# A vision tower on one core: where ScalarE copies the turned attention output in its in-order program

### Which function is being tuned?

```python
h = _L0_tok_ref(x, ...)                       # layernorm, patches @ W.T + b, layernorm
h = h + _L0_attn_ref(_layernorm(h), ...)      # the stage of the change
h = h + _L0_ffn_ref(_layernorm(h), ...)
h = h + _L1_attn_ref(_layernorm(h), ...)
h = h + _L1_ffn_ref(_layernorm(h), ...)

def _L0_attn_ref(x, qkv_w, qkv_b, proj_w, proj_b):
    q, k, v = split(x @ qkv_w + qkv_b)        # 16 heads of 16, 64 patches of an image
    attn = softmax(q @ k.T * 16 ** -0.5)
    return (attn @ v) @ proj_w + proj_b
```

### What does the change do?

In ScalarE's list for the first stage, `o_turned` (lag 4) moves in front of `exponentials` (lag 3). The lags, the data and every other engine's list stay.

```diff
-            pipeline(act, GROUPS, G, [(store_h1, 5), (exponentials, 3), (o_turned, 4), (qk_read, 2), (p_turned, 3),
+            pipeline(act, GROUPS, G, [(store_h1, 5), (o_turned, 4), (exponentials, 3), (qk_read, 2), (p_turned, 3),
                                       (v_read, 2), (a_turned, 1)], peel=2)
```

### What does the profiler show before the change?

One profiled execution on the slowest core, in us unless ns is written; L12 is line 12 of the kernel. 1 busy time (PEld: TensorE's weight loads), 2 busy tenths in 40 slices (PEclk: granted clock), 3 DMA queues, 4 the chain that ended last, 5 costly groups with the idle time before them and its releaser, 6 DMA issues. The chain is left out here.

```text
span 1455.7 us, 31942 instructions
## 1 busy us (share of the span) xinstructions
PE 1364.5 (94%) x11002; PEld 1194.4 (82%) x11002; DVE 765.0 (53%) x2180; ACT 632.4 (43%) x1311; POOL 679.9 (47%) x902
## 2 busy tenths in 40 slices
PE   7999999994999999999999998989999999999990
PEld 6888888873787788888888887868999999999990
DVE  6778777752246775555555554653333333333330
ACT  1664565552233333333333332312655655655650
POOL 5444444431344765554444443540555555555552
PEclk9999999996999999999999999999999999999995
DMA  8532233204200211111111111263555555555557
GB/s 315 158 131 92 89 101 97 104 15 155 116 16 27 71 60 41 55 48 55 55 48 50 47 40 43 80 231 99 90 101 99 96 100 100 97 99 98 98 88 130
DMA packets 84025, 132.31 MB, mean 91 GB/s; under 512 B 12864, under 2 KB 69056, under 8 KB 82624
## 3 DMA queue, kind: packets, MB, share of 16 engines
q1 hardware_dynamic: 51984, 84.74, 18.0%
q0 software_dynamic: 27312, 41.83, 16.3%
q10 hardware_dynamic: 4608, 4.20, 0.8%
HBM read 77.75 MB, written 57.16 MB: 93 GB/s over the span
## 5 line engine op out<-in xcount | busy, mean ns | idle before, releaser
L1667 PE MATMUL ps<-fc_w 128*128 128x128 f32 x2288 | 278.9, 275 | 0.3 <-ACT fc_w L990 0.3
L1667 PEld LDWEIGHTS ps<-fc_w 128*128 128x128 f32 x2288 | 266.8, 192 | 0.5 <-ACT fc_w L990 0.5
L1392 DVE TENSOR_TENSOR uv_w<-uv_w,ps 128x256 f32<-128x256 f32 x143 | 60.2, 421 | 257.2 <-ACT uv_w L1008 257.2
L850 POOL DMA_INDIRECT out<-o_w,work x72 | 111.9, 1554 | 132.9 <-DVE o_w L1401 129.7
L1000 ACT ACTIVATE fc_w<-expert_gu 128x1024 f32 x143 | 151.2, 1057 | 38.0 <-issue 38.0
L850 POOL DMA_INDIRECT odd_out<-o_w,work x71 | 110.4, 1554 | 94.1 <-DVE o_w L1401 87.8
L832 POOL DMA_INDIRECT rows_dram<-work,to_rows x128 | 127.9, 999 | 51.2 <-issue 51.2
L1684 PE MATMUL ps<-expert_d,uv_w 128*128 x572 | 147.2, 380 | 0.1
L1549 PE MATMUL ps<-work,sh_gu 128*128 128x256 f32 x512 | 118.9, 392 | 6.2 <-DVE work L1220 6.0
L765 POOL TENSOR_TENSOR b_var<-b_mv,eps_col 128x2 f32<-128x2 f32 x48 | 9.6, 201 | 245.0 <-DVE b_mv L1143 244.8
L1549 PE MATMUL ps<-expert_d,fc_w 128*128 128x256 f32 x512 | 117.1, 388 | 2.3 <-ACT expert_d L940 2.3
(11 more groups left out here) (206 smaller groups left out, 2575.1 us busy)
## 6 DMA issues: line engine op xcount, KB each, us to landing
work<-rows_dram SPq DMA_DIRECT2D x143, 144.0 KB, 2.5
expert_gu<-in_x SPq DMA_DIRECT2D x32, 384.0 KB, 3.7
expert_gu<-in_xT SPq DMA_DIRECT2D x32, 384.0 KB, 3.1
h_dram<-work ACTq DMA_DIRECT2D x32, 128.0 KB, 1.7
work<-h_dram SPq DMA_DIRECT2D x32, 128.0 KB, 2.8
out<-work SPq DMA_DIRECT2D x32, 128.0 KB, 2.4
odd_out<-work SPq DMA_DIRECT2D x32, 128.0 KB, 2.4
expert_d<-in_expert_d SPq DMA_DIRECT2D x1, 4096.0 KB, 14.6
```

The costliest lines, as they stand in the source:

```text
L850: pool.indirect_dma_start(out if j % 2 == 0 else odd_out, bass.IndirectOffsetOnAxis(ap=xg[:, j % XG, ID:ID + 1].bitcast(I32), axis=0), y[: ...
L1392: dve.tensor_tensor(hT[:, j % G].rearrange("p k t -> p (k t)"), act_g[:, j % G, :], ps[:, b, FE:2 * FE], ALU.mult).then_inc(d_read["gu"], 1)
L1667: ins = pe.matmul(ps[:, b, c * P:(c + 1) * P], w_now[:, j % 2, k, c * P:(c + 1) * P], xgT[:, j % G, k, :], start=(k == 0), stop=(k == KD - 1))
```

### How long did it take before?

| what | before |
|---|---|
| time, median of 3 runs | 1458.12 us (1458.08 to 1460.86) |
| the profiled execution: its time / its span | 1457.48 us / 1455.7 us |
| TensorE busy over the span | 1364.5 us (94%) |
| ScalarE busy over the span | 632.4 us (43%) |
| mean granted TensorE clock | 0.974 |
| TensorE busy from 200 to 300 us (first stage, full tiles) | 100.00 of 100 us |
| TensorE busy from 300 to 400 us (end of the first stage, start of the second) | 73.86 of 100 us |

### What was predicted before the run?

TensorE was taken to pace the full steps, the change mattering only where ScalarE comes late for it. The terms 3.1 - 1.8 - 2.0 = -0.7 us gave 1457.4 us, expected between 1454.0 and 1461.6.

### What happened to the run time?

New time over old: 0.9976, so close to no change.

| what | before | after |
|---|---|---|
| time, median of 13 runs each | 1458.53 us | 1455.59 us |
| ratio after / before, 95% interval | | 0.9976 (0.9968 to 0.9983) |
| the profiled execution: its time / its span | 1457.48 / 1455.7 us | 1454.98 / 1453.2 us |
| TensorE busy | 1364.5 us | 1364.5 us |
| ScalarE busy | 632.4 us | 629.9 us |

The kernel became about 3 us faster, just beyond the 0.2% within which the forecast spoke of no change.

The account below looks back on a forecast made before the run.

Parts of the forecast that it names:

- no change that counts: Whole kernel: -0.7 us, to 1457.4 us; a time within 0.2% was given a chance of 0.58.
- faster by over 0.2%: Whole kernel: the outcome of a gain above 0.2%, given a chance of 0.22; slower had 0.20.
- A full step loses 0.12 us: Full steps: keys' read 0.16 us later, some 0.12 reaching TensorE as a stall; +3.1 us over about 26 steps.
- 0.38 - 0.25: Full step on ScalarE: exponential waits 0.38 us longer for turned outputs; 0.25 us comes back, 1.96 us of work having 2.21.
- Two steps beside the weight conversion and the two that work off the last queries win 0.45 us each: Steps where the subtraction ends late: the copy fits into the wait ahead of the exponential; four times 0.45, 1.8 us won.
- In the last exponential's step the transposes start 2.0 us earlier: Last exponential's step: `p_turn` can start at the exponential's end, not behind a projection waiting for the copy; 2.0 us won.
- The sum is -0.7 us: Whole kernel: 3.1 us lost in full steps, 1.8 and 2.0 us won in the others, giving 1457.4 us.
- If all of the slack were lost the time would be 1464 us: Strongest way to slower: no slack given back, 0.38 us lost in each of 26 steps, +9.9 - 3.8; slower had 0.20.

### Why the prediction's range held, and what it left out

The change moved ScalarE's copy of the turned attention outputs in front of the next tile's exponential. The forecast was 1457.4 us in a range of 1454.0 to 1461.6, and no change that counts; measured were 1455.59 us after 1458.53 before, ratio 0.9976 (0.9968 to 0.9983). The time lies in the range, but the gain was larger than the 0.7 us forecast, and "faster by over 0.2%" had been given only 0.22.

The main cause: the new order shortens the last steps of the first stage, which work off the last tiles, by more than it lengthens the full steps, and TensorE's clock adds to it. In the last steps ScalarE copies while it would otherwise wait for the next scores, so TensorE's projection and the transposes behind it start earlier: its wait ahead of the projection of the last exponential's step (step 34) fell from 3.75 to 0.72 us. With the new order in the last five steps alone the kernel took 1455.60 us beside 1458.30 before; with it in all the other steps alone it took 1460.06. In the profiled executions of before and after the first stage became 1.7 us shorter, from the first product for the values to the last residual (314.77 to 313.05). With TensorE kept busy by extra transposes, so that the first stage ended at the full clock in either order, the order alone gave 0.8 us (312.96 to 312.20). The other 0.9 us of that stage is, by this difference, clock, from one profiled execution of each kernel. In all three profiled executions whose last steps had the old order, without enough filling, the transposes of the attention weights in step 34 ran on the low clock (1.91, 1.67 and 1.91 us), in one of three with the new order (1.97; 1.09 in the others). That the shorter waits are what keeps the clock up there is not shown: the one that lost it had the same waits in that step as the whole change.

The second stage's start took another 0.9 us less in the profiled execution (from its first transposes to the next ones 19.04 us in place of 19.94). That this comes from the change is not shown: both kernels began that stage on the low clock, and the same distance was 19.25 to 19.94 us in the three with the old order in the last steps and 19.04 to 19.73 in the three with the new.

- *A full step loses 0.12 us, because the keys' read comes later and frees the bank of the values' product later; 26 steps lose 3.1 us.* This held. The keys' read came 0.17 us later in the step and the product 0.12. The forecast wrote 0.16 for the read, though its own 0.38 - 0.25 gives 0.13. With the new order in the full steps alone the kernel took 1460.06 us beside 1458.30. The Trainium skill, Perfetto Trace Analysis, section Optimization Strategy, says that the same gap repeating over a stretch on the engine that should be full can mean too few buffers; the trace agrees in that 0.12 us a step arise at a bank that is waited for, and no run here has one bank more.
- *Two steps beside the weight conversion and the two that work off the last queries win 0.45 us each.* The mechanism held and the size was low: 0.73 us in each of the first two (11.03 to 10.29 and 11.15 to 10.42 us between the values' products), 0.53 in the others (21.55 to 20.50 for both), 2.5 in place of 1.8 us.
- *In the last exponential's step the transposes start 2.0 us earlier.* The last steps, from the last tile but one's turned output to the last residual, became 13.07 - 10.69 = 2.4 us shorter. Of this the order makes 1.4 (11.20 to 9.76 with the clock held); the rest is clock. The prediction took the old start of the transposes as a schedule. Part of it was the projection ahead of them at 1.2 GHz (1.56 us; 1.13 at full clock), and the transposes' own 1.91 us, 1.09 after, stood in its row and was not counted.
- *The sum is -0.7 us.* With the clock held the traces show 0.8 us for the order alone, but this is luck in part: the four steps won 0.7 us more than forecast and the last exponential's step 0.6 less, so two errors cancel. The step that failed is that the sum took TensorE's clock at the end of the stage as unchanged. Before, it fell in step 34 after a wait of 3.75 us, came back, fell again and rose only at 365 us; after, it stayed up through that step, fell behind it and rose before 363 us.
- *If all of the slack were lost the time would be 1464 us.* It did not come: 0.12 of the 0.38 us a step was lost.

What the clock costs was shown from the other side too: the old order with extra transposes in its waits, from step 32 up to the second stage, took 1454.36 us, 4 us less than without them. A smaller filling, which shortened the 3.75 us wait by only 1.16, left the clock to fall and gave nothing (1458.16 us). In the new order the smaller filling kept the clock up to the end of the first stage, and the kernel still took 1455.69 us: the clock was low again where the second stage started.

The profiled executions differ by 2.5 us: 0.5 lost ahead of the first values' product, 1.7 won in the first stage, 0.1 lost between the stages, 0.9 won at the start of the second, and 0.5 won near 908 us, where TensorE starts again on the low clock after a wait of 3.9 us (62.24 and 61.78 us up to its start after the next long wait), in code that the change leaves alone. Over all executions the mean granted clock was 0.975 or 0.976 in the 13 after the change and 0.971 to 0.974 in 46 of the kernel before, so the kernel after was on the low level for less of its span every time; in which steps is known for the profiled ones alone. How often either order meets the low clock in step 34 therefore stays open, and so does the share of the 2.9 us that is clock. With the new order in the last steps alone, the profiled execution lost the clock in step 34 after all, nine of ten executions had a mean clock of 0.974 or less, and the kernel took 1455.60 us where 1454.0 had been expected.

### What carries over to other kernels?

In an in-order engine's list, put first the operation whose input is ready first, and judge full steps and the steps that work off the last tiles apart: here the same order loses 0.12 us in a full step and wins 0.5 in a step that works off a tile. The two can have lists of their own, but here that was no faster than the new order everywhere (1455.60 and 1455.59 us), with a lower mean clock of TensorE. Where a stage ends in long waits of TensorE, look at the granted clock of those steps and of the next stage's start before pricing a schedule: a row measured at 0.50 is not a duration to plan with. To show what an order is worth by itself, keep the clock up in both kernels and compare the traces.

### What did the runs show of the hardware?

Useless work made a kernel faster: about 150 transposes in TensorE's waits and behind its last projection cut the old order from 1458.32 to 1454.36 us. The 88 behind the projection were all that TensorE did for 9.77 us, and the granted clock stayed at 1.00 (from 350 to 355 us: busy 5.00 us, clock 1.00). Ten of these transposes took 1.16 us off a wait, so they are short, about 0.12 us each. The granted clock stood at 0.50 or at 1.00 for many microseconds on end, and the transposes of `p_turn` took 1.91 us at the one and 1.04 at the other. The Trainium skill, TensorE: Matmul & The Clock Gate, Part 1, names two levels, 1.2 GHz idle and 2.4 GHz busy; the rows agree, with 0.50 after waits and 1.00 in the full steps. Waits alone did not decide it: the 3.75 us of step 34 were followed by the low level in the old order, and with the new order the same waits of 0.72 and 1.25 us were followed by it in one profiled execution and not in another.
